# Spread coefficients of a 16-row block: 192 columns in place of 256

### What is the reference?

```python
def step(Sstate, inp):
    q_t, k_t, v_t, a_t, b_t = inp
    Sstate = Sstate * a_t[..., None, None]
    v_pred = jnp.einsum('bhk,bhkv->bhv', k_t, Sstate)
    delta = (v_t - v_pred) * b_t[..., None]
    Sstate = Sstate + jnp.einsum('bhk,bhv->bhkv', k_t, delta)
    o_t = jnp.einsum('bhk,bhkv->bhv', q_t, Sstate)
    return (Sstate, o_t)
```

### What was edited?

The first eight rows of a block have only zero coefficients from column 8 on. The changed kernel keeps 8 columns for each of these rows and 16 for each of the last eight: 8x8 + 8x16 = 192 columns in place of 256, 256 with the factors in place of 320. The spread of a batch is formed by two GpSimd instructions in place of one, and the products read the coefficients by the new layout. The copy on ScalarE (L922) and the multiplication (L658) take their width from the tiles.

```diff
 BLK = 16
+GW = 3 * BLK * BLK // 4
...
-        coef = sb("coef", B, BLK * BLK + GRP * BLK)
+        coef = sb("coef", B, GW + GRP * BLK)
...
-            spread = step_sb("spread", B, BLK * BLK + GRP * BLK)
+            spread = step_sb("spread", B, GW + GRP * BLK)
...
-        ff_hi_gate = sb("ff_hi_gate", B * (BLK * BLK + GRP * BLK) + (1 + BLK) * BLK * GRP * B, dtype=F32R)
+        ff_hi_gate = sb("ff_hi_gate", B * (GW + GRP * BLK) + (1 + BLK) * BLK * GRP * B, dtype=F32R)
...
-            sig("dmask_done", 2), sig("sk_done", 1), sig("spread_done", 4), sig("ttf_done", 2))
+            sig("dmask_done", 2), sig("sk_done", 1), sig("spread_done", 6), sig("ttf_done", 2))
...
-                    spread_done.wait(pe, build, 2 + b + 1)
+                    spread_done.wait(pe, build, 4 + b + 1)
...
-                        spread_done.wait(dve, (build - 1), 4)
+                        spread_done.wait(dve, (build - 1), 6)
...
+                def rows_of(x, half):
+
+                    n = (half + 1) * BLK // 2
+                    first = half * BLK * BLK // 4
+                    return slice(n - BLK // 2, n), n, x[:, first:first + n * BLK // 2].rearrange("p (t s) -> p t s", s=n)
+
                 def form_sub(b, half):
 
-                    n = (half + 1) * BLK // 2
-                    t = slice(n - BLK // 2, n)
-                    nb = coef[:, b, BLK * BLK:].rearrange("p (h t) -> p h t", h=GRP)[:, :, t]
-                    g = coef[:, b, 0:BLK * BLK].rearrange("p (t s) -> p t s", t=BLK)[:, t, 0:n]
+                    t, n, g = rows_of(coef[:, b], half)
+                    nb = coef[:, b, GW:].rearrange("p (h t) -> p h t", h=GRP)[:, :, t]
                     tt(out=sub[:, b, :, t, 1:n + 1], in0=g.unsqueeze(1).broadcast_to([P, GRP, BLK // 2, n]),
                        in1=nb.unsqueeze(3).broadcast_to([P, GRP, BLK // 2, n]), op=ALU.mult).then_inc(sub_done.sem, 1)
...
-                        tt(out=spread[:, b, 0:BLK * BLK].rearrange("p (t s) -> p t s", t=BLK),
-                           in0=gc[:, b].unsqueeze(1).broadcast_to([P, BLK, BLK]),
-                           in1=sel.unsqueeze(2).broadcast_to([P, BLK, BLK]), op=ALU.mult).then_inc(spread_done.sem, 1)
+                        for half in range(2):
+                            t, n, g = rows_of(spread[:, b], half)
+                            tt(out=g, in0=gc[:, b, 0:n].unsqueeze(1).broadcast_to([P, BLK // 2, n]),
+                               in1=sel[:, t].unsqueeze(2).broadcast_to([P, BLK // 2, n]), op=ALU.mult).then_inc(spread_done.sem, 1)
...
-                        tt(out=spread[:, b, BLK * BLK:].rearrange("p (h t) -> p h t", h=GRP),
+                        tt(out=spread[:, b, GW:].rearrange("p (h t) -> p h t", h=GRP),
...
-                        nb = coef[:, b, BLK * BLK:].rearrange("p (h t) -> p h t", h=GRP)
+                        nb = coef[:, b, GW:].rearrange("p (h t) -> p h t", h=GRP)
```

### What does the profiler show before the change?

One profiled execution on the slowest core, in us unless ns is written; L12 is line 12 of the kernel. 1 busy time (PEld: TensorE's weight loads), 2 busy tenths in 40 slices (PEclk: granted clock), 3 DMA queues, 4 the chain that ended last, 5 costly groups with the idle time before them and its releaser, 6 DMA issues.

```text
span 621.2 us, 15555 instructions
## 1 busy us (share of the span) xinstructions
PE 574.9 (93%) x5073; PEld 474.2 (76%) x5073; DVE 528.9 (85%) x2034; ACT 445.9 (72%) x1529; POOL 314.5 (51%) x379
## 2 busy tenths in 40 slices
PE   5767799999989999999899999998999998999995
PEld 5656678786868787868687878686878675998995
DVE  3988989899989998999899989898999988546554
ACT  3537588888787888887878888878788796552331
POOL 3526463846383638463836384638363725243332
PEclk9778899999999999999999999999999998999998
DMA  7432011011112110121111101010101050000000
GB/s 236 144 54 64 13 48 29 9 35 59 36 43 34 48 29 8 35 60 35 44 33 47 30 10 34 9 36 9 35 11 33 8 204 2 1 2 17 3 18 34
DMA packets 15536, 25.43 MB, mean 41 GB/s; under 512 B 4704, under 2 KB 9184, under 8 KB 15072
## 3 DMA queue, kind: packets, MB, share of 16 engines
q1 hardware_dynamic: 15456, 24.44, 14.4%
HBM read 21.75 MB, written 1.11 MB: 37 GB/s over the span
## 4 chain that ended last, share of the span: by engine, by line
PE 58%; DVE 32%; ACT 5%; issue 3%; POOL 1%; DMA 0%; SPq 0%; POOLq 0%; DVEq 0%
PE bank L509 8%; PE bank L843 7%; DVE zprod L1345 6%; DVE zsub L1349 5%; DVE conv L1307 5%; PE bank L540 5%; PE bank L722 4%; PE bank L859 3%; PE bank L658 3%; PE bank L729 3%; DVE qT L1314 3%; DVE R L1430 2%; ACT bank L1050 2%; PE bank L752 2%; PE bank L518 2%
## 5 line engine op out<-in xcount | busy, mean ns | idle before, releaser
L1307 DVE SCALAR_TENSOR_TENSOR conv<-bank,w_conv,conv 128x256 f32<-128x256 f32 x288 | 125.3, 478 | 15.6 <-ACT conv L903 13.6
L1695 POOL TENSOR_TENSOR HF<-zsub,cst 128x256 f32<-128x256 f32 x32 | 21.6, 696 | 150.7 <-DVE zsub L1349 150.7
L1345 DVE TENSOR_TENSOR zprod<-sub,zsub 128x20 f32<-128x20 f32 (+15 forms) x512 | 79.8, 197 | 0.0
L1349 DVE TENSOR_REDUCE zsub<-zprod 128x4 f32<-128x20 f32 (+15 forms) x512 | 75.0, 188 | 0.0
L509 PE MATMUL bank<-xb_hi,w_hi 128*128 128x262 f32 x192 | 64.5, 336 | 6.3 <-ACT bank L1050 4.2
L903 ACT ACTIVATE conv<-bank,w_conv 128x256 f32<-128x256 f32 x96 | 45.0, 469 | 34.2 <-PE bank L509 32.8
L540 PE MATMUL bank<-wo,OT 128*128 128x256 f32 x256 | 61.6, 385 | 0.0
L1666 POOL TENSOR_TENSOR HT<-HF,DT 128x512 f32<-128x512 f32 x32 | 43.3, 1372 | 26.6 <-ACT HF L1041 23.7
L509 PE MATMUL bank<-xb_lo,w_hi 128*128 128x262 f32 x192 | 56.7, 295 | 0.0
L509 PE MATMUL bank<-xb_hi,w_lo 128*128 128x262 f32 x192 | 56.4, 294 | 0.0
L1626 POOL TENSOR_TENSOR sub<-coef 128x256 f32<-128x256 f32 (+1 forms) x64 | 54.1, 862 | 0.0
(11 more groups left out here) (180 smaller groups left out, 1812.8 us busy)
## 6 DMA issues: line engine op xcount, KB each, us to landing
DT<-cum_rows SPq DMA_DIRECT2D x16, 512.0 KB, 5.1
w_raw<-wqkvT SPq DMA_DIRECT2D x3, 768.0 KB, 4.6
wg_raw<-wgT SPq DMA_DIRECT2D x4, 512.0 KB, 4.1
wo<-owT SPq DMA_DIRECT2D x4, 512.0 KB, 4.3
gx<-gram SPq DMA_DIRECT2D x16, 64.0 KB, 2.1
x_res<-xtok SPq DMA_DIRECT2D x2, 512.0 KB, 6.2
ff_all<-wgateT SPq DMA_DIRECT2D x1, 1024.0 KB, 4.8
ff_all<-wupT SPq DMA_DIRECT2D x1, 1024.0 KB, 6.8
```

The lines of the kernel that those rows point to most:

```text
L1307: stt(out=conv[:, m], in0=view[:, :, HALO - i:XW - i], scalar=w_conv[:, bj * TILES + m, TAPS - 1 - i:TAPS - i], in1=conv[:, m], op0=ALU.mu ...
L1345: tt(out=zprod[:, b, :, 0:t + 1], in0=sub[:, b, :, t, 0:t + 1], in1=zsub[:, b, :, 0:t + 1], op=ALU.mult).then_inc(z_prod.sem, 1)
L1349: nc.vector.tensor_reduce(zsub[:, b, :, t + 1], zprod[:, b, :, 0:t + 1], AX.X, ALU.add)\
```

### What were the times without the change?

| what | value |
|---|---|
| time, median of 3 | 622.84 us |
| profiled execution: time / span in the profile | 623.03 us / 621.2 us |
| TensorE matmul busy | 574.9 us (93%), clock granted 0.973 of full |
| VectorE busy | 528.9 us (85%) |
| ScalarE busy | 445.9 us (72%) |
| GpSimd busy | 314.5 us (51%) |
| chain that ended last, by engine | PE 58%, DVE 32%, ACT 5%, issue 3%, POOL 1% |
| share of L658 in that chain | 3% |

### What happened to the run time?

The kernel needs nearly the same time, 0.43% less.

The changed kernel takes 620.0 us (median of 6 runs, 619.47 to 620.94), the kernel before 622.62 us in the same comparison (621.33 to 622.89). The ratio is 0.9957, 95% interval 0.9941 to 0.9972: 0.43% faster. In a later comparison it was 619.6 us against 623.0 us, ratio 0.9943 (0.9928 to 0.9959).

What follows compares the result with a forecast made beforehand. The prediction took TensorE to bound the step where the change acts. Fifteen steps of 0.215 us gave 3.2 us, 622.8 - 3.2 = 619.6 us; it predicted 619.7 us, between 618.4 and 621.5 us.

Steps and rivals of the forecast that it cites:

- The bound: At the broadcast (L658): TensorE bounds the step, and the broadcast, 3% of the span, is on the path in practically every step.
- The term: TensorE's broadcast: 64 columns fewer in each of four instructions, at 0.84 ns a column, save 0.215 us a step.
- Whether VectorE takes it up: VectorE's first product PT waits 0.26 us for L722, more than 0.215 us, so it starts earlier and passes the saving on.
- ScalarE: ScalarE's two copies of the coefficients get shorter, but no engine on the path waits for them.
- GpSimd: The spread gets 0.07 us longer a batch, 0.15 us a step, inside a 0.29 us wait for bp; it costs nothing.
- The sum: Over the whole kernel: 15 steps of 0.215 us, 3.2 us less, 622.8 - 3.2 = 619.6 us.
- The way to the other side: Coefficient products delayed where GpSimd also splits weights; substitution 0.3 us later in each such step, 624.5 us; chance of slower 0.06.

### Why was the prediction right?

**The bound: right, but for one step.** The forecast was that TensorE bounds the step where the broadcast stands, and that the broadcast is on the path in practically every step. It is on the chain that ended last in 14 steps, from 84 us on, before and after; in one more, around 53 us, that chain runs through ScalarE. With the multiplication put back to 320 columns, and everything else left changed, the kernel took 622.88 us, ratio to the kernel before 0.9996 (0.9982 to 1.001). So the main cause of the measured 0.43% is TensorE's 64 columns fewer in each broadcast. Nothing else in the change gave a difference clear of the scatter; the traces show two smaller gains, of 0.11 and 0.24 us, each in one step (below).

**The term: right.** The forecast took 0.84 ns a column from the neighbouring multiplication (512 columns, four instructions, 1.72 us), so 0.215 us for 4 x 64 columns. On the chain the four went from 1.27 to 1.06 us, 0.21 us. The Trainium skill, "FP8 and Floating Point Precision", section "TensorE Precision Notes", says that a true fp32 multiplication takes four passes through the array. The trace agrees: 512 columns in 0.43 us an instruction, two instructions a multiplication, are 1.68 ns a column. The granted clock is 1.00 there, 2.4 GHz, so these are four cycles.

**Whether VectorE takes it up: it did, but not by the path that was named.** The forecast compared the 0.215 us with the 0.26 us for which VectorE's product PT waited for that neighbouring multiplication, and had the chain stay on VectorE from there to the end of the substitution. The wait is now 0.02 to 0.06 us, and the idle time before the two products PT of a step fell by 3.16 us in 15 steps. But the chain stays on TensorE for two more multiplications and enters VectorE only at the tile R. In the kernel before:

```profile
275.01 0.58 PE bank L592 x8
275.60 1.07 PE bank L729 x2
...
276.69 0.07 DVE R L1430
```

VectorE waits 0.15 us for TensorE at R in this step, before and after, and R starts 0.89 us earlier in the changed kernel, just as the first product PT does. So the saving reaches the substitution on TensorE's own order; the step of the forecast was wrong about the path, and the time came out the same. In a step that has no R, as the one at 181 us, the chain takes in VectorE's second product and goes back to TensorE.

The room was nearly used up by this one cut. A further cut of the same 64 columns gave 0.4 us in the time (619.21 against 619.6 us, within the intervals) and 0.08 us a step in the trace, since TensorE then waited for a PSUM bank that VectorE's convolution taps still read.

**ScalarE: right, but for one step.** The forecast was that no engine on the path waits for its copies, so that shorter ones bring nothing. With the copy short and the multiplication wide, the kernel took 622.88 us against 623.0 us, no gain that can be told from the scatter. In the step around 53 us the copies do lie on the chain, and there they take 0.53 us in place of 0.64 us: 0.11 us, once, that the forecast had at nothing.

**GpSimd: right that it costs nothing; once it even gives something.** The forecast was 0.07 us more for a batch, 0.15 us in a step, hidden behind a wait. By shapes the two instructions average 293 and 407 ns, 0.70 us in place of 0.62 us. As instructions overlap in the records, a step's four take 1.26 to 1.30 us together where the two took 1.20 us, so the step has 0.06 to 0.10 us more and not 0.15 us. With one spread instruction and narrow multiplications the kernel took 620.28 us, within the intervals of the changed kernel's 619.6 us. In the last step that is built, around 485 us before the change, the split gives time back: VectorE's product gsel, which it holds up less, is on the chain there and takes 0.21 us in place of 0.45 us, and with one spread instruction it took 0.45 us again. The forecast had this gain of 0.24 us at nothing.

**The sum: right in size, in part by luck.** The forecast was 15 x 0.215 = 3.2 us. In the traces it is 14 steps of 0.14 to 0.23 us, 2.8 us together, and the 0.11 us of ScalarE and the 0.24 us of gsel make up for most of the difference; the medians of two comparisons differ by 2.6 and 3.4 us. Between two traces, one stretch of TensorE at 1.2 GHz more or less moves about 1 us in either direction, a third of the effect.

**The way to the other side: not taken.** It had GpSimd's coefficient products come later in the steps where GpSimd also splits weights. The products of those steps do hold up VectorE at the start of the substitution, but they did so before: of the 0.21 us gained in such a step 0.1 us or less is lost there (see below), not 0.3 us.

### What carries over to other kernels?

A cut of work on the bounding engine is worth the cut itself only up to the wait of the engine that comes next: read that wait in the timeline first (0.26 us here for a cut of 0.21 us), and count on little from the second cut of the same size (0.08 us a step here). Follow the chain past that wait as well: here it stayed on TensorE for two more multiplications. Where two engines take turns on the chain, look for the buffers by which the second holds the first: here a PSUM bank still read by VectorE. And a gain of half a per cent needs both a count of the wait in question over all steps and several runs, because a clock stretch that falls elsewhere moves a single trace by a third of it.

### What did the runs show of the hardware?

A VectorE instruction that reads two SBUF operands stood still until a GpSimd instruction ended. The product gsel in a step of the kernel before, and the GpSimd spreads beside it:

```profile
360.14 0.43 DVE L1386 TENSOR_TENSOR gsel<-gc,cst 128x32 f32<-128x32 f32 x1
```

```profile
359.90 1.20 POOL L1652 TENSOR_TENSOR spread<-gc,cst 128x256 f32<-128x256 f32 x2 [0.57 <-DVE gc L1382]
```

And in the changed kernel:

```profile
358.81 0.19 DVE L1387 TENSOR_TENSOR gsel<-gc,cst 128x32 f32<-128x32 f32 x1
```

```profile
358.57 1.30 POOL L1659 TENSOR_TENSOR spread<-gc,cst 128x64 f32<-128x64 f32 x4 [0.57 <-DVE gc L1383]
```

Before, gsel ends at 360.57 us, close to where the first of the two 0.6 us spreads must end; after, the spread's first part ends after 0.29 us, and gsel takes 0.19 us. In this step the 0.24 us are lost again within the next few instructions. The Trainium skill, "SBUF — State Buffer", section "Who interferes with whom", says that a VectorE instruction with two SBUF inputs contends with a GpSimd instruction that reads SBUF, and that the pair of ports which they share is an exclusive lock. These rows agree: gsel ends 0.05 us behind the first spread.

In the last step that is built the chain that ended last runs through gsel, and there the shorter hold reaches the time, 0.24 us once. The kernel before, then the changed one:

```profile
484.83 0.45 DVE gsel L1386
```

```profile
482.70 0.21 DVE gsel L1387
```

The changed kernel made with the wide multiplication, and the one with 192 columns, gain the same about 0.25 us at this place; the kernel with one spread instruction does not.

The same hold moves busy time from one row to another. The products of the substitution are 5.2 us busier in the page after (79.8 us before), while the instructions ahead of them (qT) are 4.7 us less busy (21.1 us in place of 25.8 us):

```profile
L1346 DVE TENSOR_TENSOR zprod<-sub,zsub 128x20 f32<-128x20 f32 (+15 forms) x512 | 85.0, 208 | 0.0
```

In a step where GpSimd splits weights, the two instructions qT took 2.71 us before, held up by GpSimd's coefficient products, and VectorE's first products 0.23 us:

```profile
371.22 2.52 POOL L1626 TENSOR_TENSOR sub<-coef 128x512 f32<-128x512 f32 x2
```

```profile
371.58 2.71 DVE L1314 SCALAR_TENSOR_TENSOR qT<-qT,conv 128x512 f32<-128x512 f32 x2
374.21 0.23 DVE L1345 TENSOR_TENSOR zprod<-sub,zsub 128x4 f32<-128x4 f32 x2
```

In the changed kernel qT slips through, GpSimd's products take longer, and VectorE's are held up in place of qT:

```profile
369.87 3.38 POOL L1631 TENSOR_TENSOR sub<-coef 128x512 f32<-128x512 f32 x2
```

```profile
370.03 1.28 DVE L1315 SCALAR_TENSOR_TENSOR qT<-qT,conv 128x512 f32<-128x512 f32 x2
371.23 1.09 DVE L1346 TENSOR_TENSOR zprod<-sub,zsub 128x4 f32<-128x4 f32 x2
...
372.48 0.88 DVE L1346 TENSOR_TENSOR zprod<-sub,zsub 128x8 f32<-128x8 f32 x2
```

The third row of products starts at 375.00 us before and at 373.51 us after, 1.49 us earlier, where VectorE was 1.55 us earlier at the start of this step's products PT: busy time that grew by 5.2 us over the run cost 0.06 us in this step.
